# A gated graph network: five layer products in a row at the head, and a new order of copies there

### What does this kernel compute?

```python
h = maximum(layernorm(x), 0)                  # x: 32 x 256 x 128
A = (adj != 0)                                # adj: 32 x 256 x 256
for l in range(5):
    m   = einsum('bnd,de->bne', h, weight[l])
    agg = einsum('bij,bid->bjd', A, m)
    gi, gh = agg @ w_ih.T + b_ih, h @ w_hh.T + b_hh      # 3 x 128 columns each
    r, z = sigmoid(i_r + h_r), sigmoid(i_z + h_z)
    n = tanh(i_n + r * h_n)
    h = (1 - z) * n + z * h
return x + h * nodemask[..., None]
```

### Which lines change?

All five layer products are issued in a row, each into a bank of its own (`p_agg[1]`, `p_z`, `p_y`, `p_s`, `p_in`). Those of layers 1, 4 and 3 are copied to SBUF by ScalarE (`out_of_bank`), and their tables are made from the copies. VectorE makes the copy of the transposed `w_ih` that ScalarE made. The lower bound on the scale is a memory cell read with the maximum of `w_hh`, so an instruction of the chain of scales goes. The second adjacency compare stands ahead of the biases, and GpSimd's first sum waits for it. ScalarE makes the `w_hh` table ahead of the second pair's `hi`.

```diff
@@ banks
-        p_v = [p_agg[1][:, 0:G3], p_in[:, 0:G3], p_y[:, 0:G3], p_y[:, 0:G3], p_y[:, 0:G3]]
+        p_v = [p_agg[1][:, 0:G3], p_z[:, 0:G3], p_y[:, 0:G3], p_s[:, 0:G3], p_in[:, 0:G3]]
@@ TensorE, start
-                pe.wait_ge(s_copied, 2)
-                layer_weights(0)
-                pe.wait_ge(s_copied, 3)
-                for l in range(1, 3):
+                pe.wait_ge(s_ih_copied, 1)
+                pe.wait_ge(s_copied, 1)
+                layer_weights(0)
+                pe.wait_ge(s_copied, 2)
+                for l in range(1, L):
                     layer_weights(l)
@@ TensorE, step
-                    for l, at in enumerate(PRODUCT_AT, 3):
-                        if k == at:
-                            pe.wait_ge(s_weights, l - 1)
-                            layer_weights(l)
@@ ScalarE
+                if l in v_copy:
+                    act.wait_ge(s_v_copied, OUT_OF_BANK.index(l) + 1)
+                    nc.scalar.activation(VT[:, l, 0, :], v_copy[l][:, :], ACT.Copy).then_inc(s_whi, 1)
+                    return
...
+            def out_of_bank(l):
+                act.wait_ge(s_pe_setup, V_0 + l)
+                nc.scalar.activation(v_copy[l][:, :], p_v[l], ACT.Copy, scale=scales[:, 0:1]).then_inc(s_v_copied, 1)
...
-                act.wait_ge(s_pe_setup, IH)
-                nc.scalar.activation(ihT[:, :], p_r[:, 0:G3], ACT.Copy).then_inc(s_copied, 1)
...
                 first_state(1, 1, range(0, 4))
-                first_hi(1, 1)
...
                 nc.scalar.activation(WT[:, 0, :], p_hn[:, 0:G3], ACT.Copy, scale=scales[:, 1:2]).then_inc(s_whi, 1)
+                first_hi(1, 1)
+                act.wait_ge(s_scales, 2)
                 layer_weights_hi(0)
-                act.wait_ge(s_pe_setup, V_0 + 1)
-                nc.scalar.activation(v1[:, :], p_v[1], ACT.Copy, scale=scales[:, 0:1])
+                out_of_bank(1)
                 aggregated_hi(-1)
-                layer_weights_hi(1)
+                out_of_bank(4)
...
                 aggregated_hi(0)
-
+                out_of_bank(3)
+                layer_weights_hi(1)
+
+                act.wait_ge(s_v_copied, 3)
                 candidate(0, 0, slice(0, COLS))
@@ VectorE, start
+                dve.wait_ge(s_pe_setup, IH)
+                nc.vector.tensor_copy(ihT, p_r[:, 0:G3]).then_inc(s_ih_copied, 1)
                 weight_scales()
...
                 aggregated_lo(-1)
+                adjacency_tile(1, 1)
                 biases()
-                adjacency_tile(1, 1)
@@ VectorE, weight_scales
-                mark(nc.vector.tensor_scalar(top[:, 4:5], top[:, 3:4], 2.0 ** -60, None, ALU.max))
-                chunk_statistics(2, 0, 3).then_inc(s_stats_own, 1)
-                settle()
-                chained(nc.vector.reciprocal(top[:, 5:6], top[:, 4:5]))
+                chained(nc.vector.reciprocal(top[:, 5:6], top[:, 3:4]))
...
+                chunk_statistics(2, 0, 3).then_inc(s_stats_own, 1)
@@ GpSimd, start
                 scale_shift(2, 0)
+                pool.wait_ge(s_a, 2)
                 first_sum(0)
-                pool.wait_ge(s_whi, 3)
-                nc.gpsimd.tensor_tensor(VT[:, 1, 1, :], v1[:, :], VT[:, 1, 0, :], ALU.subtract).then_inc(s_layer_1, 1)
                 first_lo(2, 0)
                 scale_shift(3, 1)
                 first_sum(1)
                 gated_state(0)
+                pool.wait_ge(s_whi, 3)
+                nc.gpsimd.tensor_tensor(VT[:, 1, 1, :], v_copy[1][:, :], VT[:, 1, 0, :], ALU.subtract
+                                        ).then_inc(s_layer_1, 1)
```

More of the change, by code:

```diff
@@ L29 @@
 CONVERTED = 4 * GP + 1
-PRODUCT_AT = (2 * GP, 3 * GP)
+OUT_OF_BANK = (1, 4, 3)
 HI_AT = (GP, 2 * GP + 1, 3 * GP + 1)
@@ L81, in gnn_program @@
         scales = sb("scales", [128, 3], FP32)
-        v1 = sb("v1", [128, G3], FP32)
+        v_copy = {l: sb(f"v{l}", [128, G3], FP32) for l in (1, 3, 4)}
         adj_in = [sb(f"adj_in{i}", [128, CH, N], FP32) for i in range(2)]
@@ L101, in gnn_program @@
         hh_raw = raw[:, 1024:1408].rearrange("p (g e) -> p g e", g=3)
-        ihT = raw[:, 1408:1792]
-        wlT = raw[:, 1792:2432].rearrange("p (l d) -> p l d", l=L)
+        floor = raw[:, 1408:1409]
+        hh_and_floor = raw[:, 1024:1409]
+        ihT = raw[:, 1412:1796]
+        wlT = raw[:, 1796:2436].rearrange("p (l d) -> p l d", l=L)
         y = [adj_in[1][:, 2 * i:2 * i + 2, :].rearrange("p a c -> p (a c)") for i in range(2)]
@@ L141, in gnn_program @@
         s_copied = sem("transposed_weights_copied")
+        s_ih_copied = sem("transposed_w_ih_copied")
+        s_v_copied = sem("v_out_of_bank")
         s_max = sem("weight_max_ready")
@@ L439, in step @@
                         wait(pe, s_z, k)
+                        if k == 0:
+                            pe.wait_ge(s_v_copied, 1)
                         products(p_z, 1, WT, (hi, lo), True, False)
@@ L451, in step @@
                         if k == 0:
-                            pe.wait_ge(s_whi, 3)
+                            pe.wait_ge(s_v_copied, 2)
                         products(p_in, 2, V, (ahi, alo), True, True).then_inc(s_pin, 1)
@@ L687, in weight_scales @@
                 settle()
-                mark(nc.vector.tensor_scalar(top[:, 4:5], top[:, 3:4], 2.0 ** -60, None, ALU.max))
-                chunk_statistics(2, 0, 3).then_inc(s_stats_own, 1)
-                settle()
-                chained(nc.vector.reciprocal(top[:, 5:6], top[:, 4:5]))
-                nc.vector.tensor_scalar(scales[:, 2:3], top[:, 4:5], 1.0 / (S_V * S_AGG), None, ALU.mult)
-                nc.vector.tensor_scalar(scales[:, 0:1], top[:, 5:6], S_V, None, ALU.mult)
+                chained(nc.vector.reciprocal(top[:, 5:6], top[:, 3:4]))
                 nc.vector.tensor_scalar(scales[:, 1:2], top[:, 5:6], S_V * S_AGG / S_H, None, ALU.mult
                                         ).then_inc(s_scales, 1)
-                dve.wait_ge(s_scales, 1)
+                nc.vector.tensor_scalar(scales[:, 0:1], top[:, 5:6], S_V, None, ALU.mult)
+                nc.vector.tensor_scalar(scales[:, 2:3], top[:, 3:4], 1.0 / (S_V * S_AGG), None, ALU.mult
+                                        ).then_inc(s_scales, 1)
+                chunk_statistics(2, 0, 3).then_inc(s_stats_own, 1)
+                dve.wait_ge(s_scales, 2)
             def layer_weights_lo(l):
                 dve.wait_ge(s_whi, 2 + l)
+                if l in v_copy:
+                    nc.vector.tensor_tensor(VT[:, l, 1, :], v_copy[l][:, :], VT[:, l, 0, :], ALU.subtract
+                                            ).then_inc(s_weights, 1)
+                    return
                 nc.vector.scalar_tensor_tensor(VT[:, l, 1, :], p_v[l], scales[:, 0:1], VT[:, l, 0, :],
@@ L736, in start @@
                 dve.wait_ge(s_w_in[1], 16)
-                nc.vector.tensor_reduce(w_max[:, 2:3], hh_raw, AX.XY, ALU.max, apply_absolute_value=True
+                nc.vector.tensor_reduce(w_max[:, 2:3], hh_and_floor, AX.X, ALU.max, apply_absolute_value=True
                                         ).then_inc(s_max, 1)
+                dve.wait_ge(s_pe_setup, IH)
+                nc.vector.tensor_copy(ihT, p_r[:, 0:G3]).then_inc(s_ih_copied, 1)
                 weight_scales()
@@ L903, in _ @@
             nc.gpsimd.memset(minus_half[:, :], -0.5)
+            nc.gpsimd.memset(floor, 2.0 ** -60)
             nc.gpsimd.memset(ident[:, :], 0.0).then_inc(s_pool_own, 1)
```

### What does the profiler show before the change?

One profiled execution on the slowest core, in us unless ns is written; L12 is line 12 of the kernel. 1 busy time (PEld: TensorE's weight loads), 2 busy tenths in 40 slices (PEclk: granted clock), 3 DMA queues, 4 the chain that ended last, 5 costly groups with the idle time before them and its releaser, 6 DMA issues.

```text
span 403.2 us, 6712 instructions
## 1 busy us (share of the span) xinstructions
PE 394.0 (98%) x2155; PEld 213.4 (53%) x2155; DVE 343.6 (85%) x638; ACT 305.9 (76%) x491; POOL 272.7 (68%) x245
## 2 busy tenths in 40 slices
PE   7899999999999999999999999999999999999994
PEld 6445555555555555555555555555555555555552
DVE  5998988888888898889898898898899778786876
ACT  4887878697876787878786787978787766777663
POOL 4787576666678668667768768776867745445645
PEclk9999999999999999999999999999999999999998
DMA  7675472827243747465553639472743443443243
GB/s 236 155 147 139 62 174 47 165 43 168 54 79 79 158 81 172 88 132 90 145 80 78 154 63 162 94 158 52 158 70 63 85 90 49 91 42 66 52 80 104
DMA packets 125151, 42.35 MB, mean 105 GB/s; under 512 B 99062, under 2 KB 125116, under 8 KB 125116
## 3 DMA queue, kind: packets, MB, share of 16 engines
q1 hardware_dynamic: 124496, 41.63, 50.9%
q10 hardware_dynamic: 620, 0.30, 0.3%
HBM read 13.34 MB, written 4.19 MB: 43 GB/s over the span
## 4 chain that ended last, share of the span: by engine, by line
PE 91%; DVE 4%; ACT 2%; issue 1%; DMA 1%; POOL 0%; DVEq 0%
PE p_agg L409 17%; PE p_r L426 8%; PE p_z L427 8%; PE p_r L428 8%; PE p_r L427 8%; PE p_z L428 8%; PE p_z L426 8%; PE p_in L428 4%; PE p_in L427 4%; PE p_in L426 4%; PE p_hn L428 4%; PE p_hn L426 4%; PE p_hn L427 4%; ACT h L501 1%; DMA xs<-in_x 1%
## 5 line engine op out<-in xcount | busy, mean ns | idle before, releaser
L962 POOL TENSOR_TENSOR hT<-h,hT 128x512 f16<-128x512 f32 x77 | 89.5, 1162 | 109.9 <-ACT hT L587 109.8
L972 POOL TENSOR_TENSOR zh<-z,h 128x512 f32<-128x512 f32 (+1 forms) x81 | 111.3, 1374 | 4.4 <-ACT z L581 3.3
L409 PE MATMUL p_agg<-A,hN 128*128 128x256 f16 x640 | 82.9, 273 | 0.5 <-DVE A L817 0.4
L525 ACT ACTIVATE agg<-p_agg 128x512 f16<-128x512 f32 x80 | 47.7, 597 | 37.7 <-PE p_agg L409 37.0
L409 PEld LDWEIGHTS p_agg<-A,hN 128*128 128x128 f16 x640 | 62.5, 98 | 25.4 <-issue 1.7
L843 DVE TENSOR_TENSOR ru<-ru,p_in 128x512 f32<-128x512 f32 (+1 forms) x81 | 55.0, 679 | 24.0 <-PE p_in L428 23.7
L581 ACT ACTIVATE z<-p_z,bias_rz,scales 128x512 f32<-128x512 f32 x79 | 61.3, 776 | 10.3 <-PE p_z L428 10.3
L574 ACT ACTIVATE ru<-p_r,bias_rz,scales 128x512 f32<-128x512 f32 x80 | 60.9, 761 | 2.6 <-PE p_r L428 2.6
L890 DVE SCALAR_TENSOR_TENSOR ru<-p_hn,bias_hn,ru 128x512 f32<-128x512 f32 x80 | 59.3, 742 | 0.7 <-ACT ru L574 0.5
L809 DVE TENSOR_TENSOR agg<-p_agg,agg 128x512 f16<-128x512 f32 x80 | 54.5, 681 | 1.3 <-ACT agg L525 1.3
L559 ACT ACTIVATE p_s<-ru,bias,scales 128x512 f32<-128x512 f32 (+1 forms) x49 | 37.9, 773 | 18.0 <-DVE ru L843 17.8
(11 more groups left out here) (130 smaller groups left out, 759.4 us busy)
## 6 DMA issues: line engine op xcount, KB each, us to landing
adj_in<-in_adj SPq DMA_DIRECT2D x16, 512.0 KB, 4.2
xs<-in_x SPq DMA_DIRECT2D x16, 256.0 KB, 4.3
out<-adj_in SPq DMA_DIRECT2D x14, 256.0 KB, 2.5
hN<-hT SPq DMA_TRANSPOSE x77, 3.1
h<-in_L_gnn_weight SPq DMA_DIRECT2D x1, 320.0 KB, 5.2
hT<-hN SPq DMA_TRANSPOSE x16, 3.1
out<-adj_in ACTq DMA_DIRECT2D x1, 256.0 KB, 2.4
out<-h SPq DMA_DIRECT2D x2, 128.0 KB, 2.4
```

Of the source, the lines that this page charges most:

```text
L409: t = nc.tensor.matmul(p_agg[w][:, b * N:(b + 1) * N], hN[:, pair, part, 2 * b + hf, :], A[:, pair, 2 * b + hf, :], start=(m == 0), stop=( ...
L962: nc.gpsimd.tensor_tensor(hT[:, pair, 1, :], h[:, pair, :], hT[:, pair, 0, :], ALU.subtract).then_inc(s_lo, 1)
L972: nc.gpsimd.tensor_tensor(zh[k % 2][:, cols], z[k % 2][:, cols], h[:, slot(k), cols], ALU.mult).then_inc(s_zh, 1)
```

### How fast was the old version?

| | us |
|---|---|
| time, median of 3 runs (405.1 to 405.17) | 405.15 |
| profiled execution | 405.02 |
| its span | 403.2 |
| TensorE matmuls busy | 394.0 (98%) |
| VectorE / ScalarE / GpSimd busy | 343.6 / 305.9 / 272.7 |
| TensorE busy, 0 to 12.3 us | 9.36 |
| TensorE busy, 12.3 to 19.7 us | 6.76 of 7.40 |
| TensorE busy, 19.7 to 30 us | 10.23 of 10.30 |
| TensorE busy, 30 to 395 us | all of it |

### Faster or slower?

Run time stayed within half a per cent, down by 0.36%.

The changed kernel takes 403.56 us (median of 8 runs, 403.4 to 404.17) against 405.15 us: a ratio of 0.9964, 95% interval 0.9956 to 0.9973. That is 1.59 us less. Its profiled execution took 403.49 us, with a span of 401.7 us against 403.2 us. Lines of the kernel have moved by some places: the layer products are L348 now (L344), the aggregation L414 (L409), the first of three products L431 (L426).

A forecast was written before the change was run, and what follows sets the result against it. TensorE was taken to bound the kernel from about 26 us to the last steps, other engines counting only at the head. 1.3 us there plus 0.3 us at the head: 405.15 - 1.6 = about 403.5 us, range 402.8 to 404.2.

The forecast's parts named there:

- The bound stretch: From about 26 us to the last steps TensorE never idles; two products of 0.65 us leave, 1.3 us less.
- The rival: Products of layers 3 and 4 stood in slack, or the head makes the gain: putting back changes nothing; no chance given.
- What they cost at the head: Two more products on TensorE until about 12.5 us, 0.2 to 0.3 us past the first aggregation's old start; idle time absorbs it.
- ScalarE at the first gates 0.4 us sooner: At the head ScalarE loses a 0.47 us copy, so it reaches the first gates about 0.4 us sooner.
- Room for the copy on VectorE: At the head VectorE can take ScalarE's 0.47 us copy while it waits for the maxima.
- VectorE gains about 0.9 us from a compare kept apart from GpSimd's sum: Second adjacency compare, 1.59 us against 0.70 us for the first: apart, VectorE is ready earlier for the first candidate.
- ScalarE's two new pieces, about 1.15 us ahead of the candidate, eat most of VectorE's gain: Ahead of the first candidate, two pieces of about 0.58 us each replace 0.99 us of ScalarE idling.
- The head in all: All changes before about 26 us together were given 0.3 us less.
- TensorE's wait for the aggregation: TensorE's later wait at the head, 0.56 us, was to shrink a little at best.
- The way to 405.0 us: If the head hangs on ScalarE, its two pieces push everything 1.15 us later, eating the 1.3 us; no separate chance given.

### Why the time was right, and where a step of the head was not

The main cause of the gain is that two layer products left the stretch in which TensorE never idles. Leaving these two out of the kernel before, with the tables of their layers made from another product so that all other work stayed, took 1.29 us off (404.97 to 403.68 us); putting two such products back into the changed kernel added 1.20 us (403.56 to 404.76 us). The whole change is worth 1.59 us.

- **The bound stretch: right.** Two products of 0.65 us that nothing covers, 1.3 us. Both of these runs measure it, and the trace of the kernel with the products put back shows each one at 0.65 us again. The rival, that they stood in slack or that the new head makes the gain, fell.
- **What they cost at the head: absorbed, as said, but mis-sized.** The products were to end at about 12.5 us and delay the first aggregation by 0.2 to 0.3 us. They ended at 12.91 us: 0.89 us for the first, whose row counts its time through the pipeline, and four times 0.65. The aggregation started 0.44 us later. The chain of waits now runs through these products, and VectorE waited 0.30 us for the sum of what was aggregated, but that sum began only 0.06 us later than before (14.45 against 14.39 us). By the first product on the aggregated state only 0.07 us of it was left (15.67 against 15.60 us). The work did move into idle time: TensorE is busy for 394.0 us before and after, in a span that is 1.5 us shorter.
- **ScalarE at the first gates 0.4 us sooner: nearly, by another way.** They started 0.32 us sooner (17.25 against 17.57 us). The `w_hh` table came 0.97 us sooner, at 11.21 us, but GpSimd's subtraction for the second pair, from 12.38 to 13.54 us, with VectorE's scaled variance held beside it for 0.81 us, let only 0.32 us through to GpSimd's shift for the third pair (14.80 against 15.12 us), which ScalarE needs. Room for the copy on VectorE: right, 0.55 us, and the reduction behind it still began 0.11 us sooner.
- **VectorE gains about 0.9 us from a compare kept apart from GpSimd's sum: the step that failed.** The compare did fall from 1.59 to 0.68 us. But the sum was only put behind it, and met the next operation: the addition of the biases went from 0.16 to 1.15 us, and the statistics started at 17.04 us in place of 16.89. With the compare put back alone the time was 403.67 us, the same. With the biases read from PSUM the addition took 0.16 us beside the sum, and the statistics came at 15.97 us. Earlier statistics alone would not have served either: with the compare put back they came 0.46 us sooner, counted from the `w_hh` table, and the candidate no sooner. VectorE's scaled variance then meets GpSimd's subtraction for the third pair, and in the kernel before, in the changed one and in the one with the compare put back VectorE's first product of the gate starts 0.01 us after that subtraction ends.
- **ScalarE's two new pieces, about 1.15 us ahead of the candidate, eat most of VectorE's gain: not in this kernel.** There was no such gain to eat. The pieces (the copy of a product out of its bank and a table) fit into the idle time with 0.17 us to spare, and VectorE still ended last. Only where the biases came from PSUM did they bound the candidate.
- **The head in all: right in size.** 0.3 us was forecast. The first matmul that needed the third step's aggregated state started at 25.83 against 26.09 us, 0.26 us. The traces say where it comes from: from the start of GpSimd's shift for the third pair to the end of its subtraction it is 3.78 us before and after, so VectorE began the gate's product 0.32 us sooner, as the shift did, and 0.26 us of this reached the candidate. Which part of the change made the shift sooner is not settled: with the copy of `w_ih` put back on ScalarE the kernel took 403.80 us, too close to 403.56 us to tell. TensorE's wait for the aggregation in front of that matmul did not shrink (0.61 against 0.56 us).
- **The way to 405.0 us did not occur.** It needed ScalarE to be the last to arrive ahead of the candidate; VectorE was.

The sum of the rows is 1.30 + 0.26 = 1.56 us. The whole times give 1.59 us less 1.29, so 0.3 us, for the head, with intervals too wide to prove that part alone. That the head came out at the forecast size is partly luck: the forecast built it on a gain of VectorE's that did not come, less pieces of ScalarE's that did not bind.

### To carry to other kernels

Look for work on the bounding engine that stands where it never idles and could run where it does: here 1.30 us moved away gave 1.29 us, and one row of the chain of waits priced it. Then see what the work costs where it goes: the 0.44 us by which it delayed the aggregation had shrunk to 0.07 us a few microseconds later. When two engines hold each other up, moving one operation away may only hand the wait to the next one that meets the same partner, as here: follow the chain to the next operation that needs both, before counting a gain. A gain on one engine counts only up to the next engine that arrives at the same point.

### What did the runs show of the hardware that was not expected?

**An operation of two values waits for a whole sum.** The addition of the biases took 1.15 us beside GpSimd's sum and ended with it (15.85 + 1.15 and 15.82 + 1.16 us); with one operand in PSUM it took 0.16 us beside the same sum, and the statistics, also beside it, ran at their usual 0.87 us. The Trainium skill, page "SBUF — State Buffer", section "SBUF: two separate sides", says that VectorE and GpSimd share a port pair which the operation that starts first holds for its whole instruction, and counts a VectorE operation with two SBUF inputs among those that need it, against a GpSimd operation that reads SBUF, as this sum does. The trace agrees with that rule, with 1.15 us against 0.16 us.

**The hold goes the other way too.** The profiled execution with the products put back took 405.47 us, 0.71 us above that kernel's median. Its timeline about the second compare:

```profile
14.99 0.68 DVE L839 TENSOR_SCALAR A<-adj_in 128x1024 f16<-128x1024 f32 x1
15.06 0.67 POOL L956 TENSOR_TENSOR shift<-minus_mean,rstd 128x4 f32<-128x4 f32 x1
```

GpSimd's shift of four values took 0.67 us in place of 0.20, as VectorE's compare had begun 0.07 us ahead of it. ScalarE waits for that shift, and the third step's first matmul on the aggregated state came at 26.55 us, 0.72 us later than in the changed kernel's trace; 0.26 us of this is the later start of the shift (15.06 against 14.80 us), 0.47 us the hold. With the compare put back, where the shift started at 15.01 us and took 0.20 us, that matmul came at 26.04 us. In the changed kernel the shift won by 0.26 us (14.80 against 15.06 us), and with the copy of `w_ih` put back on ScalarE by 0.08 us; it took 0.20 us both times. The run with the biases from PSUM shows the same hold (0.61 us). So the new order has made a race between two instructions that costs about 0.5 us where it is lost. Two of the changed kernel's eight runs took 404.09 and 404.17 us, about 0.6 us above the rest. That may be this race, but their traces were not taken, and with the compare put back, behind the shift, the runs spread from 403.38 to 403.99 us as well.
